# Next batch's keys begun in the first-half rounds, and one head per value matmul

### What does this kernel compute?

```python
H = 16
Qp = Q @ Wq + bq            # Q: layernorm(x), 8 x 64 x 256
Kp = K @ Wk + bk            # K: the context, 8 x 1601 x 256
Vp = Kp @ Wv + bv
# split in 16 heads of 16 columns: Qh, Kh, Vh
scores = jnp.einsum('bhqd,bhkd->bhqk', Qh, Kh) / math.sqrt(dh)
attn = jax.nn.softmax(scores, axis=-1)
Oh = Qh + jnp.einsum('bhqk,bhkd->bhqd', attn, Vh)
```

### What was edited?

Of the next batch, all "t" and the first five "k" (written "t+" and "k+") are done in the rounds of this batch's first half, and the last three "k" in those of its second half. The maximum's transposes ("m") stand behind all value units, and behind all rounds. The key units use other banks, and the second half's "b" two banks in place of three. The context load of the batch after next is started in the same rounds. A value matmul takes one head (17 columns of weights, 64 queries) where it took two heads (34 columns, 128 columns of both heads' queries, of which half of the result was used); four heads lie at the partitions 0, 32, 64 and 96 of `bkO`, which is cleared once at the start. The output is copied by one instruction and turned by two transposes, before by two and four. TensorE's batches are written out.

```diff
@@ the orders
             for t in range(1, KT):
                 order.append(("v", t))
-                if t % 2:
-                    while w < min(UG, 4 + (t - 1) // 2 * 3):
+                if t > 1 and t % 2 == 0:
+                    while w < min(UG, 4 + (t - 2) // 2 * 3):
                         order.append(("b", w))
                         w += 1
                 if t == KT - 4:
                     order.append(("p", 0))
-                if t == KT - 3:
-                    order.append(("m", 0))
             assert w == UG
+            return order + [("m", 0)]
+
+        def rounds(g, n):
+
+            return ([("s", g * UG + m) for m in range(n, min(UG, n + 2))],
+                    [("a", g * UG + m) for m in range(max(0, n - 2), min(UG, n))])
+
+        def first_half(last):
+
+
+            order = [] if last else [("t+", 0)]
+            for n in range(0, UG + 2, 2):
+                scores, values = rounds(0, n)
+                step, maxima = n // 2, [("b", UG + w) for w in range(n, min(UG, n + 2))]
+                if not last:
+                    order += [("t+", t) for t in ((1,) if step == 0 else (2 * step, 2 * step + 1)) if t < NTR]
+                order += scores
+                if not last and 0 < step <= NC:
+                    order.append(("k+", step - 1))
+                order += maxima
+                if ("b", UB - 1) in maxima:
+                    order.append(("p", 1))
+                if n >= UG and not last:
+                    order.append(("k+", NC))
+                order += values
+            return order + [("m", 1)]
+
+        def second_half(beside):
+
+
+            order, keys_ = [], list(range(NC + 1, NKP)) if beside else []
+            for n in range(0, UG + 2, 2):
+                scores, values = rounds(1, n)
+                if n != 2:
+                    order += [("k", k) for k in keys_[:1]]
+                    keys_ = keys_[1:]
+                order += scores + values
             return order
...
+        def batch_order(first, last=False):
+            return ([] if first else second_half(True)) + value_order() + first_half(last)
@@ TensorE, values and output
                         for j, t, place in unit(u):
-                            jj = g * NPJ + j
-                            r = 64 * (jj % 2)
-                            mm = pe.matmul(bkO[r:r + 2 * VW, (jj // 2) * P:(jj // 2 + 1) * P],
-                                           vaug[0:keys(t), t, 2 * jj:2 * jj + 2, :].rearrange("p h v -> p (h v)"),
-                                           prob[0:keys(t), n % RP, place * P:(place + 1) * P],
-                                           start=(t == 0 and jj < 2), stop=(t == KT - 1),
-                                           skip_group_check=True)
+                            for e in range(2):
+                                h = g * HG + 2 * j + e
+                                r = 32 * (h % 4)
+                                mm = pe.matmul(bkO[r:r + VW, (h // 4) * SQ:(h // 4 + 1) * SQ], vaug[0:keys(t), t, h, :],
+                                               prob[0:keys(t), n % RP, place * P + e * SQ:place * P + (e + 1) * SQ],
+                                               start=(t == 0 and h < 4), stop=(t == KT - 1), skip_group_check=True)
                         mm.then_inc(s_pv, 1)
...
-                        for blk in range(H // 4):
+                        for blk in range(H // 8):
                             mm = pe.transpose(bank[0][:, blk * P:(blk + 1) * P], osb[:, blk * P:(blk + 1) * P],
@@ TensorE, batches
-            over_batches(ET.PE, lambda i, first: body(i, first, batch_order(first)))
+            for i in range(NB):
+                body(i, i == 0, batch_order(i == 0, i == NB - 1))
@@ GpSimd
+                if not last:
+                    third_parts(i + 1, range(NC), False)
+                    pool.wait_ge(s_ms, (i + 1) * UB)
+                    batch_queries(i + 1)
+                    third_parts(i + 1, range(NC, NC + 1), False)
```

More of the change, by code:

```diff
@@ L99, in bkX, with bkK @@
         def bkX(n):
-            return [bank[3], bank[4], bank[5], bank[6]][n % 4] if n < UG else [bank[3], bank[4], bank[2]][(n - UG) % 3]
+            return [bank[3], bank[4], bank[5], bank[6]][n % 4] if n < UG else [bank[3], bank[4]][(n - UG) % 2]
         bkS = [bank[5], bank[6]]
-        bkK = [bank[3], bank[4], bank[2]]
+        def bkK(n, first):
+            return [bank[3], bank[4], bank[2]][n % 3] if first else bank[{NC + 1: 3, NC + 2: 4}.get(n, 2)]
         bkH = [bank[2], bank[3], bank[6], bank[7]]
@@ L183, in perceiver_kernel @@
         vaug = ab("vaug", [P, KT, H, VW])
-        osb = ab("osb", [P, H // 4 * P])
+        osb = ab("osb", [P, H // 4 * SQ])
         prob = ab("prob", [P, RP, CH * P])
@@ L189, in perceiver_kernel @@
         mpt = ab("mpt", [P, NPJ, 4], BF16)
-        rec = ab("rec", [P, H // 4, 2])
+        rec = ab("rec", [P, H // 8, 4])
         attn.close()
@@ L283, in perceiver_kernel @@
         s_mrow = sem("s_mrow")
+        s_oz = sem("s_oz")
         s_st = sem("s_st")
@@ L947, in value_order @@
                     order.append(("p", 0))
-                if t == KT - 3:
-                    order.append(("m", 0))
             assert w == UG
-            return order
[L953 to L984, removed]
@@ L994, in perceiver_kernel @@
         TAIL_ORDER = []
-        for kind, n in score_order(1, False):
+        for kind, n in second_half(False):
             TAIL_ORDER.append((kind, n))
@@ L1001, in over_batches @@
         def over_batches(eng_type, body):
-            body(0, True)
-            with nc.Fori(1, NB, engines=(eng_type,)) as i:
-                body(i, False)
+            body(0, True, False)
+            with nc.Fori(1, NB - 1, engines=(eng_type,)) as i:
+                body(i, False, False)
+            body(NB - 1, False, True)
         @block.sync
@@ L1096, in batch_queries, with third_parts @@
                 pool.tensor_copy(qb[:, :, :], qst[0:QR, :, bass.ds(i * SQ, SQ)]).then_inc(s_qb, 1)
[L1098 to L1102, removed]
+            def third_parts(b, units, first):
+                for k in units:
                     g, c = divmod(k, NC)
-                    pool.wait_ge(s_k2, i * NKP + k + 1)
+                    pool.wait_ge(s_k2, b * NKP + k + 1)
                     if not first and c == 0:
-                        pool.wait_ge(l_kw[g], i * 96)
+                        pool.wait_ge(l_kw[g], b * 96)
                     w = width(c)
@@ L1110, in body @@
                                        kp[1][:, g, c * CH * P:c * CH * P + w], ALU.subtract).then_inc(s_k3, 1)
+            def body(i, first, last):
                 if first:
+                    third_parts(0, range(NKP), True)
                     pool.wait_ge(l_qst, 96)
@@ L1116, in body @@
                     pool.memset(vaug[:, :, :, DH:VW], 1.0).then_inc(s_ones, 1)
-                    pool.memset(osb[:, :], 0.0).then_inc(s_ones, 1)
-                    pool.wait_ge(s_ones, 2)
+                    pool.wait_ge(s_ones, 1)
+                else:
+                    third_parts(i, range(NC + 1, NKP), False)
                 for t in range(KT):
@@ L1164, in body @@
                                            scale=DH ** -0.5).then_inc(s_qf, 1)
-                    if kind == "t":
+                    b = i + 1 if kind in ("t+", "k+") else i
+                    if kind in ("t", "t+"):
                         c, kt = divmod(n, KD)
-                        act.wait_ge(s_tr, i * NTR + n + 1)
-                        if n == 0 and not first:
-                            act.wait_ge(s_v, i * NV)
+                        act.wait_ge(s_tr, b * NTR + n + 1)
+                        if n == 0 and kind == "t+":
+                            act.wait_ge(s_v, b * NV)
                         w = width(c)
@@ L1174, in body @@
                         if kt == 1 and more:
-                            load_ctx(i + 1, c)
-                    elif kind == "k":
+                            load_ctx(b + 1, c)
+                    elif kind in ("k", "k+"):
                         g, c = divmod(n, NC)
-                        act.wait_ge(s_kproj, i * NKP + n + 1)
-                        if c == 0 and not first:
-                            act.wait_ge(l_kw[g], i * 96)
+                        act.wait_ge(s_kproj, b * NKP + n + 1)
+                        if c == 0 and kind == "k+":
+                            act.wait_ge(l_kw[g], b * 96)
                         w = width(c)
-                        act.activation(kp[0][:, g, c * CH * P:c * CH * P + w], bkK[n % 3][:, 0:w],
+                        act.activation(kp[0][:, g, c * CH * P:c * CH * P + w], bkK(n, kind == "k" and first)[:, 0:w],
                                        ACT.Identity, bias=bkc[:, g:g + 1]).then_inc(s_k1, 1)
@@ L1210, in body @@
                         act.wait_ge(s_pv, i * UB)
[L1211 to L1214, removed]
```

(88 more changed lines are left out.)

18 lines of the change are left out of this document (8 added, 10 removed).

### What does the profiler show before the change?

The page is one execution under the profiler, slowest core; times in us unless marked ns, Lnnn a source line. Parts: engine busy times, 40 slices in busy tenths (PEclk is TensorE's granted clock), DMA queues, the critical chain, the costliest instruction groups (busy, mean ns, idle before and its releaser), DMA issues.

```text
span 661.6 us, 15329 instructions
## 1 busy us (share of the span) xinstructions
PE 562.5 (85%) x5429; PEld 407.6 (62%) x5429; DVE 332.0 (50%) x736; ACT 297.6 (45%) x578; POOL 174.3 (26%) x241
## 2 busy tenths in 40 slices
PE   2977899889989998998999899899988455499997
PEld 2654577567757766776776677578567324256665
DVE  2645554656556465655636555553661655322221
ACT  2412565546556554655655465565535121022222
POOL 2223313512431350243135024313620100401111
PEclk9966999999999999998999999999989575589999
DMA  8688636835962682586278259607820810268882
GB/s 227 136 229 215 148 89 180 217 67 173 223 149 84 187 217 57 173 223 149 89 187 218 50 173 223 149 0 188 221 54 1 261 57 0 82 215 293 292 293 81
DMA packets 67446, 103.77 MB, mean 157 GB/s; under 512 B 7616, under 2 KB 46257, under 8 KB 67424
## 3 DMA queue, kind: packets, MB, share of 16 engines
q1 hardware_dynamic: 53312, 88.79, 50.4%
q10 hardware_dynamic: 13296, 13.12, 7.1%
q0 software_dynamic: 816, 1.58, 0.7%
HBM read 77.86 MB, written 25.59 MB: 156 GB/s over the span
## 4 chain that ended last, share of the span: by engine, by line
PE 35%; DMA 19%; issue 15%; SPq 13%; DVE 8%; POOL 8%; ACT 3%; POOLq 0%; DVEq 0%; ACTq 0%
SPq L1054 10%; PE bank L1378 8%; DMA kst<-k_parts 8%; DMA k_parts<-kp 7%; POOL kp L1109 7%; PE bank L726 5%; PE bank L745 4%; PE bank L1362 4%; PE bank L1291 3%; PE bank L1333 3%; PE bank L1273 2%; SPq L1045 2%; DMA x_sb<-in_x 1%; DVE cxT_part L1472 1%; DVE res L1483 1%
## 5 line engine op out<-in xcount | busy, mean ns | idle before, releaser
L1496 DVE TENSOR_REDUCE mx<-bank 128x1 f32<-128x512 f32 x192 | 121.7, 686 | 83.3 <-PE bank L1333 83.0
L1198 ACT ACTIVATE prob<-bank 128x512 f32<-128x512 f32 (+1 forms) x208 | 115.1, 594 | 92.3 <-PE bank L1362 91.0
L1378 PE MATMUL bank<-prob,vaug 128*34 128x128 f32 (+1 forms) x1664 | 111.0, 278 | 0.0
L1109 POOL TENSOR_TENSOR kp<-res,kp 128x512 bf16<-128x512 f32 x64 | 59.3, 927 | 173.9 <-DVE kp L1490 172.7
L1378 PEld LDWEIGHTS bank<-prob,vaug 128*34 128x34 f32 (+1 forms) x1664 | 88.8, 113 | 15.8 <-issue 9.4
L1291 PE MATMUL bank<-cxT_part,wk_part 128*128 128x512 f32 (+1 forms) x384 | 94.2, 384 | 2.9 <-DVE res L1483 2.9
L1207 ACT ACTIVATE res<-bank 128x512 f32<-128x512 f32 (+1 forms) x104 | 61.3, 597 | 64.0 <-PE bank L1307 45.4
L1125 POOL TENSOR_TENSOR vaug<-res 128x256 f32<-128x256 f32 (+1 forms) x104 | 74.3, 728 | 53.4 <-ACT res L1207 53.4
L1304 PE MATMUL bank<-wkv_parts,cxT_part 128*128 128x512 f32 (+1 forms) x208 | 83.5, 431 | 2.0 <-DVE qtok L1552 2.0
L1483 DVE SCALAR_TENSOR_TENSOR res<-bank,bkc,kp 128x512 f32<-128x512 f32 x64 | 40.5, 632 | 86.0 <-ACT kp L1183 85.9
L1333 PE MATMUL bank<-kst,qb 96*64 96x512 bf16 (+1 forms) x512 | 65.5, 355 | 20.0 <-DMA kst<-k_parts 19.6
(11 more groups left out here) (183 smaller groups left out, 530.5 us busy)
## 6 DMA issues: line engine op xcount, KB each, us to landing
kst<-k_parts SPq DMA_DIRECT2D x192, 200.1 KB, 5.3
w_sb<-in_L_ffn_W SPq DMA_DIRECT2D x18, 1024.0 KB, 5.9
cx<-in_ctx ACTq DMA_DIRECT2D x24, 512.0 KB, 4.1
k_parts<-kp SPq DMA_DIRECT2D x48, 256.0 KB, 4.3
k_parts<-kp SPq DMA_DIRECT2D x48, 144.2 KB, 4.8
qst<-q_parts SPq DMA_DIRECT2D x6, 256.0 KB, 5.1
a_slots<-empty SPq DMA_DIRECT2D x1, 1419.0 KB, 12.0
x_slots<-empty SPq DMA_DIRECT2D x1, 1408.0 KB, 6.1
```

The costliest lines, as they stand in the source:

```text
L1109: pool.tensor_tensor(kp[2][:, g, c * CH * P:c * CH * P + w], res[:, k % RR, 0:w], kp[1][:, g, c * CH * P:c * CH * P + w], ALU.subtract).th ...
L1198: act.activation(prob[0:rows_, n % RP, :], bkS[n % 2][0:rows_, :], ACT.Exp).then_inc(s_exp, 1)
L1378: mm = pe.matmul(bkO[r:r + 2 * VW, (jj // 2) * P:(jj // 2 + 1) * P], vaug[0:keys(t), t, 2 * jj:2 * jj + 2, :].rearrange("p h v -> p (h v)" ...
L1496: dve.tensor_reduce(mx[:, g * NPJ + j, c:c + 1], bkX(n)[:, :], AX.X, ALU.max).then_inc(s_mx, 1)
```

### How fast was the old version?

| what | value |
|---|---|
| median of 3 runs | 664.0 us |
| the profiled execution: time, span | 663.73 us, 661.6 us |
| TensorE matmuls busy | 562.5 us (85%) |
| TensorE weight loads busy | 407.6 us (62%) |
| VectorE, ScalarE, GpSimd busy | 332.0, 297.6, 174.3 us |
| value matmuls (line 1378), x1664 | 111.0 us busy, 278 ns one |
| mean granted clock of TensorE | 0.929 |
| HBM traffic | 103.77 MB, 157 GB/s |

### What did the forecast say?

TensorE was taken to set a batch's time. From 664 us, 22 for waits, 1 for fewer output transposes and copy and 4 for value pairs came off, 4 for the maximum's copy went on: 641 us, 8 times in 10 between 620 and 662.

### What happened to the run time?

Change in run time: -6.3%.

The changed kernel takes 620.62 us (median of 4 runs, 619.85 to 623.23) beside 662.88 us; the ratio is 0.937, with a 95% interval of 0.933 to 0.941. The profiled execution took 623.23 us, its span is 621.4 us.

What follows compares the result with a forecast made beforehand.

Steps and rivals of the forecast that it cites:

- A batch is bound by TensorE and its waits are 3.4 us, of which 3.2 go: 22 us: TensorE's waits for context parts, key loads and maxima: 3.2 of 3.4 us a batch go in seven batches, 22 us gained.
- The copy of the maximum's row costs 0.5 us in eight batches, 4 us: With the maximum's transpose behind all value units, its row is copied with little work behind it: 4 us given back.
- Its terms for the orders: Earlier keys and separate transposes gain 22 us of waits; the later copy of the maximum's row gives 4 us back.
- Unrolling gives nothing, since the loop shows no gap: Writing out TensorE's batches was given no gain, because its loop showed no gap in the kernel before.
- A value pair takes 30 ns, so 4 us are gained: Value units: 32 narrow load and matmul pairs take 0.96 us where 16 took 1.00 us, in 104 double units.
- The strongest way to the other side, 45 ns a pair and 683 us,: Value pairs issue no faster than 45 ns, 1.44 us for 32, costing 46 us; slower by over 1% had 0.13.
- breaking even: Value work of 32 narrow pairs costs the same as the 16 wide ones at 31 ns a pair.

### Why was the prediction right in its direction and low in its size?

The main cause of the 42 us is the orders: the next batch's transposes and keys begun half a batch earlier. They took the waits for key loads out of each batch, and only without these waits are faster value matmuls worth anything. The orders alone (with TensorE's batches written out) took 636.5 us, 25.2 us less than before; the value matmuls alone took 703.0 us with TensorE's loop and 664.9 us, no change, without it; both together took 620.6 us, 16 us less than the orders alone.

- *A batch is bound by TensorE and its waits are 3.4 us, of which 3.2 go: 22 us.* Right in kind. The waits for context parts, key loads and maxima are gone from the changed kernel's six middle batches, and with the orders alone a batch took 54.3 us in place of 57.7 us on average. The size came from a stretch of 140 us with few waits for key loads (3.3 us); over six whole batches TensorE waited 12.6 us for them, and 25.1 us in all, 4.2 us a batch.
- *The copy of the maximum's row costs 0.5 us in eight batches, 4 us.* This was too much: the wait for it is 0.2 us in each of batches 1 to 6, as it was before, and 0.8 us in two others (2.8 us in all, 1.8 us before). New instead was a wait of 0.8 us a batch for the exponentials, 5.9 us from 80 to 480 us, which the prediction did not name. Its terms for the orders come to a gain of 18 us; the orders alone gave 25 us.
- *Unrolling gives nothing, since the loop shows no gap.* This read the loop with the body it had. With the body that the narrow value matmuls make longer, the old orders lose 3.2 to 3.7 us at six turns of TensorE's loop and run at half clock behind each, 38 us in all. With the new orders the two forms can hardly be told apart (616.4 us with the loop, 620.6 us without).
- *A value pair takes 30 ns, so 4 us are gained.* This is the step that failed. A pair takes 18 ns: 32 pairs 0.58 us, where 16 of the wide ones took 1.00 us. The row it was sized from, a score pair of 64 columns at 36 ns, has weights over all columns of the array, so that it can't show what neighbours in other column groups do. The prediction said that overlap would matter and then sized it halfway. With the same matmuls in two column groups 32 pairs took 1.01 us. The price of a pair thus follows the number of groups: 32 ns in two, 18 ns in four.
- *What the term is worth.* At 0.42 us in each of 104 double units it is 44 us, which would have made the sum 601 us. Only 16 us came. The periods show where the rest went. With the orders alone a batch takes 54.3 us; with narrow matmuls as well, and key loads cut to a quarter, 49.4 us, so some 4.9 us of the 5.5 us of a batch come through (up to 0.5 us of it is the output copy, for which the orders alone still waited 2.9 us in six batches). With full key loads the mean is 52.9 us. The difference, 3.5 us a batch, is 2.1 us of gaps, TensorE standing still in the middle of units for up to 3.8 us while the DMA engines are full, and 1.4 us more busy time at the clock of 0.50 (1.2 GHz) that follows the long ones.
- *No loss by instruction fetch.* The prediction had no term for it. A program of the same form and length with short key loads has no gaps and takes 598.7 us, 22 us less. Each gap of over 0.8 us in the changed kernel ends 2.5 to 2.9 us after a packet of the instruction queue has moved, and with the value matmuls in two column groups, where TensorE is slower, the gaps stand ahead of the same matmuls and most are shorter (6.7 us in sum for 14.8 us). So TensorE reaches the end of the instructions it has before the next ones are there; their fetch shares the DMA engines with the key loads.
- *The strongest way to the other side, 45 ns a pair and 683 us,* did not come: pairs are issued at 18 ns. Its sum was wrong too, since 46 us more than breaking even are 691 us by the prediction's own terms (664 - 22 + 4 - 1 + 46). The value matmuls did make the kernel slower in one case, alone and in the loop, but by the loop's turns, longer waits and the clock.

The measured 620.6 us lies at the very end of the range of 620 to 662 us, and that it lies inside is luck. A value term 40 us too small was in part cancelled by a loss to instruction fetch and clock, 22 us, that the prediction did not have.

### What carries over to other kernels?

A matmul whose weights fill a fraction of the columns should be priced by how many column groups its neighbours use, and a row with full columns doesn't give that price. Before making an engine faster, look at which wait comes next: here the same edit was worth nothing, 16 us, or cost 41 us, depending on when the keys were started and on the form of the loop. After an engine's instruction count goes up, read the packets of the instruction queue and the idle time that nothing ends, and look for both beside full DMA engines and at the turns of loops.

### What did the runs show of the hardware?

Matmuls in different column groups of TensorE overlap: 32 pairs of load and matmul with 17 columns of weights and 64 columns of float32 took 1.01 us in two groups and 0.58 us in four, 1.74 times as fast. The Trainium skill, "TensorE: Matmul & The Clock Gate", Part 3 on packing small matmuls, has 2.38 times for three column groups of 32 with 512 columns; the runs agree that more groups shorten the time and that the gain stays under the ratio of the groups, here 1.74 for twice as many.

TensorE can outrun its instructions. This shows as idle time inside a unit, up to 3.8 us, while DMA engines are full, and goes with shorter data loads; and at turns of a loop, 3.2 to 3.7 us with the DMA engines all but idle. In four kernels 19 gaps of 0.5 to 3.8 us end 2.5 to 3.1 us after the last instruction packet before them moved, whether the engines were full or idle; one, of 4.8 us at a loop's turn, ends 4 us after it. The loop of before, with 618 pairs of weight load and matmul in its body, shows no such gap; the same orders with 824 (208 more, less two output transposes) show it at six turns, and the new orders in a loop of about the same length showed it at one turn. Why so few there was not found out. The Trainium skill, "Runtime: NRT & Kernel Launch", section "Instruction fetch mechanics", says that an engine's instructions come in blocks by a DMA queue of its own, that TensorE holds 2048 of them, and that a taken branch to a block that isn't held has to wait for it. The gaps at the turns agree with the waiting. The body of 824 pairs has 1648 loads and matmuls, fewer than 2048, so that figure doesn't say at which length the turns begin to cost; the runs show none at 618 pairs and gaps at 824. That such a fetch is mostly hidden in a straight program holds for the orders alone (no gap in 42 packets) but not for the changed kernel (14.8 us of gaps in 55 packets).

The granted clock fell from 1.00 to 0.50 behind gaps of 3.2 to 3.8 us of TensorE, and behind one wait of 1.92 us for key loads; behind gaps of the changed kernel it was 0.61 on average over the 3.7 us behind one of 1.59 us, at 106 us, and stayed at 1.00 behind one of 1.38 us, at 214 us.
